# A two-layer graph network on one core: regrouped VectorE passes and empty turns in the dense stage, extra matmul streams in the second layer

**Trace summary.** The page is one execution under the profiler, slowest core; times in us unless marked ns, Lnnn a source line. Parts: engine busy times, 40 slices in busy tenths (PEclk is TensorE's granted clock), DMA queues, the critical chain, the costliest instruction groups (busy, mean ns, idle before and its releaser), DMA issues. The chain is left out here.

```text
span 2173.8 us, 32985 instructions
## 1 busy us (share of the span) xinstructions
PE 1370.2 (63%) x7045; PEld 1081.4 (50%) x7047; DVE 1550.4 (71%) x4551; ACT 1066.2 (49%) x2756; POOL 1568.7 (72%) x1593
## 2 busy tenths in 40 slices
PE   1331624526163442616288888888659999999998
PEld 0220523315152331405144555455449999999998
DVE  5447667586776858676759999999666766776776
ACT  1341635435163543626258888888614544443331
POOL 5777777777777777777777777777737777777740
PEclk9775866758586775858578888888775555555555
DMA  6531423224132322312157787777558888887740
GB/s 95 93 98 26 121 66 101 83 58 127 26 113 73 108 78 67 90 36 59 34 159 230 235 250 238 231 238 234 179 133 188 195 188 189 192 189 176 155 109 20
DMA packets 445804, 287.00 MB, mean 132 GB/s; under 512 B 363297, under 2 KB 394383, under 8 KB 445681
## 3 DMA queue, kind: packets, MB, share of 16 engines
q1 hardware_dynamic: 388455, 237.18, 39.5%
q0 software_dynamic: 50496, 48.42, 9.8%
q10 hardware_dynamic: 6730, 0.21, 0.8%
HBM read 172.85 MB, written 116.72 MB: 133 GB/s over the span
## 5 line engine op out<-in xcount | busy, mean ns | idle before, releaser
L590 POOL DMA_INDIRECT work<-in_x,idx_stage x784 | 770.0, 982 | 249.8 <-issue 235.2
L1362 PE MATMUL ps<-rec,work 128*128 x2368 | 520.8, 422 | 31.4 <-issue 19.9
L1362 PEld LDWEIGHTS ps<-rec,work 128*128 128x128 f32 x2368 | 510.3, 332 | 42.1 <-issue 41.2
L431 POOL DMA_INDIRECT agg<-rec,row_i x392 | 416.0, 1061 | 122.2 <-issue 118.5
L1289 POOL DMA_INDIRECT rec<-vt,edge_tab x392 | 370.6, 946 | 120.9 <-issue 115.7
L743 PE MATMUL ps<-ident,work 128*128 128x128 f32 x392 | 81.3, 370 | 424.5 <-ACT work L631 424.2
L631 ACT ACTIVATE work<-work,small 128x64 f32<-128x64 f32 x784 | 265.8, 426 | 115.8 <-DVE small L859 115.8
L743 PEld LDWEIGHTS ps<-ident,work 128*128 128x128 f32 x392 | 62.4, 190 | 436.1 <-ACT work L631 436.1
L1312 ACT ACTIVATE ps<-ps,rec 128x64 f32<-128x64 f32 x784 | 168.9, 303 | 124.0 <-PE ps L1362 122.2
L1393 DVE TENSOR_TENSOR work<-ps,norm_x 128x1024 f32<-128x1024 f32 x152 | 185.6, 1221 | 37.2 <-PE ps L1362 28.6
L1404 DVE TENSOR_TENSOR work<-ps,work x152 | 105.1, 691 | 124.0 <-ACT ps L1312 107.4
(11 more groups left out here) (221 smaller groups left out, 2147.3 us busy)
## 6 DMA issues: line engine op xcount, KB each, us to landing
work<-in_x SPq DMA_DIRECT2D x98, 512.0 KB, 4.0
agg<-work SPq DMA_DIRECT2D x49, 520.0 KB
work<-agg SPq DMA_DIRECT2D x49, 520.0 KB, 4.3
x1t<-work SPq DMA_DIRECT2D x49, 512.0 KB, 5.2
vt<-work SPq DMA_DIRECT2D x49, 512.0 KB
work<-vt SPq DMA_DIRECT2D x98, 256.0 KB
work<-x1t SPq DMA_DIRECT2D x98, 256.0 KB
out_x<-work SPq DMA_DIRECT2D x97, 256.0 KB, 2.9
```

Source lines behind the costliest of these rows:

```text
L431: pool.indirect_dma_start(agg, bass.IndirectOffsetOnAxis(ap=row_i[:, a:a + 1].bitcast(U32), axis=0), rec[:, a, 0:ROW], None, bounds_check= ...
L590: pool.indirect_dma_start(xg[s][:, a:a + D], None, x, bass.IndirectOffsetOnAxis(ap=idx_stage[s][:, i:i + 1].bitcast(U32), axis=0), bounds_ ...
L1362: last = pe.matmul(acc[:, bass.ds(to[k], D)], onehot[:, r * OH + k * P:r * OH + (k + 1) * P], msgs[:, bass.ds(of[k], D)], start=False, sto ...
```

**Old kernel.**

| | before |
|---|---|
| time, median of 3 | 2179.66 us (2172.57 to 2179.66) |
| the profiled execution | 2175.59 us, span 2173.8 us |
| granted TensorE clock, whole span | 0.686 |
| TensorE matmuls busy | 1370.2 us (63%) |
| VectorE busy | 1550.4 us (71%) |
| ScalarE busy | 1066.2 us (49%) |
| GpSimd busy | 1568.7 us (72%) |

**Reference program.**

```python
h = relu(layernorm(x))
# layer 1
xl, xr, e = h @ W_l + b_l, h @ W_r + b_r, edge_attr @ W_e
logits = einsum(leaky_relu(xl[src] + xr[dst] + e, 0.2), att)        # per edge and head
alpha  = segment_softmax(logits, dst)
out = segment_sum(xl[src] * alpha, dst) + bias
out = (out - mean) * rsqrt(var + eps) * gamma + beta                # over all nodes
x = x + gelu(out + h)
# layer 2
h = relu(layernorm(x))
dis = rsqrt(1 + in_degree)
out = segment_sum((h @ W)[row] * dis[row] * dis[col], col) + b      # edges and self loops
x = x + out
```

**Patch.** In the scatter the rows that are no end of a run go to spare rows behind the table (`agg` has grown by one row per edge), where before an index out of bounds made the store skip them; the bounds check is gone. In the dense stage the factors of the first normalization are computed for all chunks at once ahead of the loop, not in each turn. VectorE's passes of one turn stand in another order, so that passes on different chunks alternate, `add_sums` comes after `make_x1`, and the centring is a pass of its own. Three empty turns stand in front of the last chunk, whose sum in PSUM is made without `agg`, which is added afterwards. SyncE loads in another order. In the second layer TensorE runs 24 bf16 matmuls in front of its work and four matmuls with 512 bf16 columns and zero weights behind each batch of eight; they add zero to the bank of the batch's last tile. The next batch's columns are read ahead of these streams, and the tables of steps are loaded by two engines' queues.

```diff
+BUBBLE = 3
+STREAMS = 4
...
-                dve.tensor_scalar(skips, is_end[:, :], -SKIP, SKIP, ALU.mult, ALU.add)
+                dve.tensor_tensor(skips, dst_i[:, :], spare_row, ALU.subtract)
...
-                dve.tensor_tensor(row_i[:, :], dst_i[:, :], skips, ALU.add)
+                dve.tensor_tensor(skips, skips, is_end[:, :], ALU.mult)
+                dve.drain()
+                dve.tensor_tensor(row_i[:, :], skips, spare_row, ALU.add)
...
                     pool.indirect_dma_start(
                         agg, bass.IndirectOffsetOnAxis(ap=row_i[:, a:a + 1].bitcast(U32), axis=0),
-                        rec[:, a, 0:ROW], None, bounds_check=last_row, oob_is_err=False).then_inc(stored[j % 2], 16)
+                        rec[:, a, 0:ROW], None, bounds_check=None).then_inc(stored[j % 2], 16)
...
+        LAST = CHUNKS - 1
+        slots = list(range(LAST)) + [None] * BUBBLE + [LAST]
+
+        def chunk_in(slot):
+            return slots[slot] if 0 <= slot < len(slots) else None
+
+        def each(slot, *stages):
+            if chunk_in(slot) is not None:
+                for stage in stages:
+                    stage(chunk_in(slot))
...
-                load_agg(0)
-                for j in range(CHUNKS + 7):
-                    if j + 1 < CHUNKS:
-                        if j + 1 >= EARLY:
-                            load_x(j + 1)
-                        load_agg(j + 1)
-                    if 0 <= j - 3 < CHUNKS:
-                        store_x1(j - 3)
-                    if 0 <= j - 6 < CHUNKS:
-                        store_v(j - 6)
+                load_x(EARLY)
+                for j in range(len(slots) + 7):
+                    each(j - 3, store_x1)
+                    each(j - 6, store_v)
+                    if EARLY < j + 2 < CHUNKS:
+                        load_x(j + 2)
+                    if j + 1 >= EARLY:
+                        each(j + 1, load_agg)
...
                 def z_sum(m):
-                    pe.wait_ge(agg_in_z, m + 1)
+                    if m < LAST:
+                        pe.wait_ge(agg_in_z, m + 1)
+                    else:
+                        pe.wait_ge(x1_made, m - 1)
...
-                def scale_shift(m):
-                    scale, at = nw_of(NW_SCALE, m), slice(m * ROWS, (m + 1) * ROWS)
...
-                    dve.reciprocal(scale, norm_x[:, 0, at])
-                    dve.drain()
-                    dve.scalar_tensor_tensor(out=nw_of(NW_SHIFT, m), in0=norm_x[:, 1, at], scalar=-0.5,
-                                             in1=scale, op0=ALU.mult, op1=ALU.mult)
+                def factors(a, b):
+                    at = slice(a * ROWS, b * ROWS)
+                    dve.reciprocal(norm_x[:, 0, at], norm_x[:, 0, at])
+                    dve.drain()
+                    scale, shift = (t3(norm_x[:, i, at], ROWS)[:, :, DVE_ROWS:ROWS] for i in range(2))
+                    dve.scalar_tensor_tensor(out=shift, in0=shift, scalar=-0.5, in1=scale, op0=ALU.mult, op1=ALU.mult)
                     dve.drain().then_inc(x_scaled, 1)
...
+                    if m < LAST:
+                        dve.tensor_tensor(t3(z[m % 2], D), rows, over_r(bn_b[:, :], ROWS), ALU.mult).then_inc(agg_in_z, 1)
+                        dve.drain().then_inc(agg_taken, 1)
+                    else:
+                        dve.tensor_tensor(rows, rows, over_r(bn_b[:, :], ROWS), ALU.mult)
+                        dve.drain()
+                        dve.wait_ge(z_made, m + 1)
+                        dve.tensor_tensor(t3(z[m % 2], D), t3(z[m % 2], D), rows, ALU.add).then_inc(agg_in_z, 1)
...
-                for j in range(CHUNKS + 6):
+                for j in range(len(slots) + 6):
+                    if chunk_in(j - 4) in root_after:
+                        scale_out(chunk_in(j - 4))
+                    each(j - 5, make_v)
                     if EARLY <= j < CHUNKS:
-                        scale_shift(j)
-                    if 0 <= j - 1 < CHUNKS:
-                        add_sums(j - 1)
-                    if j - 4 in root_after:
-                        scale_out(j - 4)
-                    if 0 <= j - 5 < CHUNKS:
-                        make_v(j - 5)
-                    if 0 <= j - 3 < CHUNKS:
-                        variance(j - 3)
-                    if 0 <= j - 2 < CHUNKS:
-                        make_x1(j - 2)
+                        dve_rows(j)
+                    each(j - 3, variance)
+                    if EARLY <= j < CHUNKS:
+                        dve_rows_scaled(j)
+                    each(j - 2, make_x1)
+                    each(j - 1, add_sums)
+                    each(j - 2, centre)
...
+                for a in range(24):
+                    pe.matmul(bank_of(acc, 2 + a % 5)[:, 0:2 * P], ident[:, 0:D].bitcast(BF16), ident[:, :].bitcast(BF16),
+                              start=True, stop=True)
...
                         for k in range(BATCH):
-                            last = pe.matmul(acc[:, bass.ds(to[k], D)],
-                                             onehot[:, r * OH + k * P:r * OH + (k + 1) * P],
-                                             msgs[:, bass.ds(of[k], D)],
+                            pe.matmul(acc[:, bass.ds(to[k], D)],
+                                      onehot[:, r * OH + k * P:r * OH + (k + 1) * P],
+                                      msgs[:, bass.ds(of[k], D)],
+                                      start=False, stop=True, skip_group_check=True)
+                        bank = (to[BATCH - 1] // 512) * 512
+                        if r + 1 < OH_RING:
+                            to, of = load_columns(r + 1)
+                        for c in range(STREAMS):
+                            at = r * OH + c % 4 * 256
+                            last = pe.matmul(acc[:, bass.ds(bank, 512)], nothing[:, 0:P], onehot[:, at:at + 256].bitcast(BF16),
                                              start=False, stop=True, skip_group_check=True)
                         last.then_inc(batches_done, 1)
-    agg = nc.dram_tensor("agg", (NT, ROW), F32, kind="Internal").ap()
+    agg = nc.dram_tensor("agg", (NT + EP, ROW), F32, kind="Internal").ap()
```

More of the change, by code:

```diff
@@ L83 @@
 BIG = 1.0e30
-SKIP = float(1 << 20)
 LN_EPS = 1e-5
@@ L147, in build @@
         blocks_needed = sb("blocks_needed", [1, CHUNKS], I32)
-        last_node = sb("last_node", [1, 1], I32)
         att_b = sb("att_b", [P, D])
@@ L172, in build @@
         sums_tmp = sb("sums_tmp", [P, 7, ROWS])
-        nw = sb("nw", [P, 7, S_RING, ROWS])
+        nw = sb("nw", [P, 5, S_RING, ROWS])
         vecs = sb("vecs", [1, 3, D])
@@ L199, in build @@
         skips = work[:, 3 * ALLT:4 * ALLT]
+        spare_row = work[:, 6 * ALLT:7 * ALLT].bitcast(I32)
         block_in = work[0:1, 4 * ALLT:4 * ALLT + CHUNKS * BLOCKS].rearrange("p (m k) -> p m k", k=BLOCKS)
@@ L267, in _ @@
                 pool.memset(chunk_first[:, 0:1], N - CHUNK).then_inc(chunks_known, 1)
-                pool.iota(last_node[:, :], pattern=[[0, 1]], base=N - 1, channel_multiplier=0).then_inc(chunks_known, 1)
+                pool.iota(spare_row, pattern=[[1, ALLT]], base=NT, channel_multiplier=ALLT).then_inc(chunks_known, 1)
                 pool.iota(row_n, pattern=[[1, ET]], base=0, channel_multiplier=0).then_inc(chunks_known, 1)
@@ L277, in _ @@
                 pool.wait_ge(ident_zero, 2)
-                pool.wait_ge(chunks_known, 8)
             @block.vector
@@ L425, in finished @@
                 pool.sem_inc(stored_blocks, 1)
-            last_row = pool.value_load(last_node[0:1, 0:1], min_val=0, max_val=N - 1)
             for j in range(BLOCKS):
@@ L476, in build @@
         ps_turn, ps_v = ps[:, 2048:3072], ps[:, 3072:4096]
-        NW_DIS, NW_SUM, NW_VAR, NW_STD, NW_SCALE, NW_SHIFT, NW_OUT = range(7)
+        NW_DIS, NW_SUM, NW_VAR, NW_STD, NW_OUT = range(5)
         root_after = [m for m in range(CHUNKS) if m % 2 or m == CHUNKS - 1]
@@ L522, in load_x, with load_agg @@
                         sp.wait_ge(x1_stored[m % X_RING], 16 * (m // X_RING))
+                        sp.wait_ge(centred, m - X_RING + 1)
                     sp.dma_start(xd_of(m), chunk_at(x, D, m)).then_inc(xd_in[m % X_RING], 16)
+                def load_agg(m):
+                    if m >= 2:
+                        sp.wait_ge(agg_taken, m - 1)
+                    sp.wait_ge(o_blocks, sp.value_load(blocks_needed[0:1, m:m + 1], min_val=1, max_val=BLOCKS))
+                    sp.dma_start(ad[m % 2], chunk_at(agg, ROW, m)).then_inc(ad_in[m % 2], 16)
                 for j, v in enumerate((bias, gamma, beta)):
@@ L529, in _ @@
                     load_x(m)
+                for m in range(EARLY):
+                    load_agg(m)
                 sp.wait_ge(edges_done, 1)
@@ L537, in _ @@
                 sp.wait_ge(pads_stored, 48)
[L539 to L543, removed]
                 def store_x1(m):
@@ L674, in rows @@
                 def rows(m):
-                    act.wait_ge(x_scaled, m + 1)
```

(121 more changed lines are left out.)

**Estimate beforehand.** The prediction took TensorE at half clock, about 77 us behind GpSimd's gathers, to bound the second layer, and the scatter, then VectorE, the dense stage. Sum: 2178 - 55 - 28, about 2095 us, range 2065 to 2150.

**Effect.** Change in run time: +15.6%.

The change makes the kernel slower: 2516.4 us (2510.88 to 2523.77) against 2177.64 us (2172.57 to 2179.66), a ratio of 1.156 with a 95% interval of 1.152 to 1.160. That is 339 us more, where 83 us less were forecast.

A forecast was written before the change was run, and what follows sets the result against it.

The forecast's parts named there:

- fewer small passes and hidden drains: Dense stage, VectorE, busy 91% and bounding the stage: these give it perhaps 25 us.
- the term for the reordered passes: Dense stage, VectorE's turn: fewer small passes and hidden drains, perhaps 25 us gained; no waits between engines priced.
- the 28 us that the forecast gave this stage: Dense stage in all: gain about 30 us, less a few for the empty turns and added writes.
- forecast 10: End of the dense stage: the last chunk's shorter tail gives another 10 us.
- not up to 45 less: Scatter of the dense stage, 538 us: without the bounds check it may end up to 45 us earlier.
- not some 20: Second layer: TensorE catches up with the gathers and the layer ends some 20 us behind them.
- Three terms: Second layer, a batch at 2.4 GHz: half of 3.52 us, four streams at about half of 379 ns, 2.9 with waits.
- The slower case given with a chance of 0.13: Second layer: clock stays at 1.2 GHz, streams cost 224 us, kernel about 2320 us, dense gain included; slower 0.13.

**Why the prediction was wrong.**

The main cause is one move that the forecast booked as part of a gain: in the dense stage VectorE's `add_sums`, the pass that puts `agg` into PSUM, went from the front of its turn to behind `make_x1`, the pass that adds the GELU to `x`. It made a turn of that stage 15.7 us long instead of 9.7. Moved back alone, it brought the kernel from 2516.4 to 2214.22 us; made alone in the kernel before, it took that one from 2175.54 to 2522.91 us. The second cause is the streams: taken out alone they gave 64 us back, put alone into the kernel before they cost 46.

**The dense stage.** The forecast said: VectorE bounds this stage at 91% busy, fewer small passes and hidden drains give it some 25 us, the gain is about 28. The step that failed is the term for the reordered passes: it priced their busy time and put the waits that the new order makes between the engines at nothing, without a reason. TensorE's `z_sum`, the matmuls that add the normalized rows to that sum in PSUM, needs `add_sums`; behind it in TensorE's turn stands `weigh`, the product with `W2`; and VectorE's `make_v`, which scales that product, needs `weigh`. Early in the turn, `add_sums` left TensorE the rest of VectorE's turn for `z_sum` and `weigh`. With `add_sums` at the end, in one turn of the changed kernel, TensorE is idle for 5.2 us, then runs 7.5 us of `z_sum` and 2.7 us of `weigh`, and VectorE, at the head of its next turn, waits for `weigh`. These waits come to 318.8 us in 47 turns, where before it lost 6.1 us there. VectorE fell from 91% to 52% busy with no more work to do. In the same turn the input of `weigh`, ScalarE's ReLU of the transposed rows, was ready at 1471.82, and the PSUM that it writes had been read by `make_v` at 1484.61; yet it ran at 1496.70, behind `z_sum`:

```profile
1470.82 1.00 ACT L726 ACTIVATE work<-ps 128x1024 f32<-128x1024 f32 x1
...
1483.38 1.23 DVE L1164 TENSOR_TENSOR work<-ps,nw 128x1024 f32<-128x1024 f32 x1 [6.46 <-PE ps L839]
...
1496.70 2.69 PE L839 MATMUL ps<-w,work 128*128 128x128 f32 x16
```

The Trainium skill, "PSUM — Partial Sum Buffer", section "Engine vs sequencer instructions", states that VectorE's and ScalarE's queues are strictly first in, first out and that matmuls start and complete in program order; this trace agrees, with 12.1 us in which that `weigh` could have run and did not.

That wait is not the root. With `weigh` alone put ahead of `z_sum` in the changed kernel the wait for it fell to 5.3 us, yet a turn still took 13.4 us and the kernel 2411.36: VectorE then waited 211.2 us for ScalarE's square, which follows the GELU of the late sum. The late `add_sums` comes back to VectorE by both ways, and the trace puts the wait down to the one that arrives last.

The clock was lower too: it fell from 0.85 to 0.71 in the same stretch of the dense stage. In that turn, after the idle 5.2 us, the two halves of `z_sum` took 3.78 us each, against 1.98 in a turn of the kernel before at the full clock. An estimate from these durations: up to 3.6 us of that turn's 16.05 are the lower clock's; the kernel before had slow halves in some turns as well.

With `add_sums` put back and no streams the kernel took 2146.72 us, 28 less than before, and its gathers started 22.5 us earlier. That is near the 28 us that the forecast gave this stage, but by luck, for the shares are others. VectorE's turn did become shorter, 8.9 us against 9.5 (both without the last chunk), but VectorE then stood idle for 17.40 us until the last load of `agg`: the scatter, and not VectorE, bounded the end of the stage, and the shorter turn was worth nothing by itself. What was gained are 18 us in the tail of the last chunk (forecast 10) and 5 us because the last load went out earlier. The scatter without bounds check took 534 us instead of 538, not up to 45 less; in the changed kernel, beside a slower dense stage, it took 526. The second layer of this kernel was also 8 us shorter (560 against 568); what made it so was not tried.

**The second layer.** The forecast said: the streams lift the clock to 2.4 GHz, a batch takes 2.5 to 2.9 us instead of 3.5, TensorE catches up with the gathers, 55 us are gained. The layer became 59 us longer instead (627 against 568). The clock rose, but to a mean of 0.81, and a batch came to 4.1 us (148 in the 606 us from the first to the last, 1900.8 to 2506.7). The layer ended 136 us behind the gathers, not some 20. Three terms were mis-sized. The matmuls of a batch fell to 2.39 us on average (354.0 / 148), not 1.76; the four streams cost 1.34 (185.5 us for 555 recorded ones), not 0.76; and TensorE, which had been busy all but 42 us of the layer, was now idle for 111, of which up to 12 can be the 37 streams missing in the trace (an estimate from their mean of 334 ns). The sum line of windows that cover the layer, with its length and TensorE's busy time first, after:

```profile
sum 628.00, PE 517.22 PEld 407.01 DVE 396.92 ACT 225.72 POOL 370.67; mean PE 172.41 PEld 135.67 DVE 132.31 ACT 75.24 POOL 123.56
```

and before:

```profile
sum 568.00, PE 525.92 PEld 514.26 DVE 392.92 ACT 226.69 POOL 370.38; mean PE 175.31 PEld 171.42 DVE 130.97 ACT 75.56 POOL 123.46
```

All that the faster clock saved was spent on the streams, and the idle time came on top. Both levels stand a few batches apart in the layer after, batch, streams, next batch:

```profile
2401.30 3.51 PE L1400 MATMUL ps<-rec,work 128*128 x16
...
2404.60 1.91 PE L1409 MATMUL ps<-work,edge_tab 128*128 128x512 bf16 x4
...
2406.31 3.51 PE L1400 MATMUL ps<-rec,work 128*128 x16
...
2414.99 1.99 PE L1400 MATMUL ps<-rec,work 128*128 x16
...
2418.03 1.03 PE L1409 MATMUL ps<-work,edge_tab 128*128 128x512 bf16 x4 [1.04 <-issue]
...
2418.90 1.99 PE L1400 MATMUL ps<-rec,work 128*128 x16
...
2421.31 1.03 PE L1409 MATMUL ps<-work,edge_tab 128*128 128x512 bf16 x4 [0.42 <-issue]
...
2422.22 1.99 PE L1400 MATMUL ps<-rec,work 128*128 x16
```

At the low level a batch with its streams takes 5.0 us, at the high one 3.3 (3.9 where the gap ahead of the streams was 1.04 us); before, four batches at the low level without streams took 13.92 us, 3.5 each. So the best batch is hardly better than the old one, and with a clock that keeps falling back the mean is worse. The Trainium skill, "TensorE: Matmul & The Clock Gate", section "What's actually happening", says that the throttled state is the default and activity releases it; the rise from 0.50 to 0.81 agrees. The layer before stood at 0.50 with TensorE 96% busy, which that statement does not explain. What the forecast lacked was the price of the streams at either level, and that the clock would move between the levels.

**The other side.** The slower case given with a chance of 0.13, 2320 us with a clock that stays at 1.2 GHz, is not what happened: the clock rose, and the larger part of the loss lay in the stage that was booked as a gain. By its own terms that case should have read 2374 us (2178 + 224 - 28).

What stays open: whether other counts of streams would pay, why the clock keeps moving between its levels, and what makes the changed kernel's layer 15 us longer than that of the kernel before with the streams alone (627 against 612). None of these was tried. The bounds check, the tail of the last chunk and the loads were not tried one by one either.

**What to carry to other kernels.**

When passes of a software pipeline change places on one engine, follow each moved pass to who waits for it and back again: in engines that work in order, a pass put at the end of a turn takes away the slack of everything behind it, even if no engine gets more work. Undo the move itself rather than the wait that the trace names; if the wait only moves, the wait that was named was not the root. Before a shorter turn is booked as a gain, look at what the end of the stage waits for: here it was a transfer, and the turn's gain became idle time. Work that is added to raise the clock has to be paid out of what the clock gives back, so price it at both levels and with the clock's mean, not its best.

**What was not expected of the hardware.**

TensorE's clock did not settle with the streams: in one layer the same batch of 16 matmul records takes 3.51 and 1.99 us within 20 us of time, and the mean over 200 us is 0.81. At the full clock a batch does not take half: 1.99 us of 3.51, and in the changed kernel gaps of 0.4 to 1.2 us, mostly put down to issue, appear ahead of many streams at the high level and of none at the low one (counted over the batches whose records are complete). An indirect store without a bounds check was hardly quicker, although it wrote every row: 1.36 us from one to the next (534 / 392) where the dense stage ran at its usual pace, 1.34 (526 / 392) beside the slow dense stage, against 1.37 with the check.
